# Retention and feed-forward as one program, with normalisation by pairs of tiles and scores one chunk ahead

## The edit

The two programs become one, `first_stages`. Normalisation runs by pairs of tiles (`PairNorm`), the pairs entered as soon as their tiles are ready, inside the chunk loop and the feed-forward loop. LoRA operands are loaded first, on ScalarE's queue; four LoRA products are made ahead of the projections and four inside the chunk loop, each copied out of PSUM by ScalarE. GpSimd takes over the gains (`gains`), the sum of weights and LoRA (`weights_full`) and the low parts (`weights_low`) from VectorE, inside the loop, and does `prepare_first` behind them. TensorE makes chunk c+1's scores and chunk c+2's projection between chunk c's cross and inner products; the state alternates between two copies, and its update comes ahead of the chunk's output.

```diff
+class PairNorm:
...
+    def dve_moments(self, dve, t):
+        dve.bn_stats(self.stats[:, t, :], self.x[:, t, :]).then_inc(self.s_stats, 1)
+        dve.wait_ge(self.s_stats, t + 1)
+        dve.bn_aggr(self.mv[:, t, :], self.stats[:, t, :]).then_inc(self.s_mv, 1)
+    def pool_power(self, pool):
+        pool.memset(self.power[:], -0.5).then_inc(self.s_rstd, 1)
+    def pool_rstd(self, pool, p):
+        cols = slice(2 * p, 2 * p + 2)
+        pool.wait_ge(self.s_mv, 2 * p + 2)
+        pool.tensor_scalar(self.var[:, cols], self.mv[:, cols, 1], LN_EPS, None, ALU.add).then_inc(self.s_rstd, 1)
+        pool.wait_ge(self.s_rstd, 2 * p + 2)
+        pool.tensor_tensor(self.rstd[:, cols], self.var[:, cols], self.power[:, cols], ALU.pow).then_inc(self.s_rstd, 1)
+    def dve_scale(self, dve, t):
+        dve.wait_ge(self.s_rstd, 2 * (t // 2) + 3)
+        dve.tensor_scalar(self.x[:, t, :], self.x[:, t, :], self.mv[:, t, 0:1], self.rstd[:, t:t + 1],
+                          ALU.subtract, ALU.mult).then_inc(self.s_x, 1)
+    def bank(self, p):
+        return self.banks[p].rearrange("p (k q) -> p k q", k=KD)
+    def tensor(self, pe, p):
+        pe.wait_ge(self.s_x, 2 * p + 2)
+        for j in range(2):
+            for k in range(KD):
+                last = pe.transpose(self.bank(p)[:, k, j * P:(j + 1) * P], self.x[:, 2 * p + j, k * P:(k + 1) * P],
+                                    self.ident)
+        last.then_inc(self.s_tr, 1)
+    def scalar_hi(self, act, p):
+        act.wait_ge(self.s_tr, p + 1)
+        act.activation(self.xT_h[:, :, 2 * p * P:(2 * p + 2) * P], self.bank(p), ACT.Copy).then_inc(self.s_hi, 1)
+    def dve_lo(self, dve, p):
+        cols = slice(2 * p * P, (2 * p + 2) * P)
+        dve.wait_ge(self.s_hi, p + 1)
+        dve.tensor_tensor(self.xT_l[:, :, cols], self.bank(p), self.xT_h[:, :, cols].bitcast(F32), ALU.subtract)\
+           .then_inc(self.s_lo, 1)
 class FfnOperands:
-    N_LOADS = 2 * (1 + 2 + 2) + 2
...
+    def load_lora(self, act, d):
+        for j, name in enumerate(("up", "down")):
+            act.dma_start(self.lora_a[j][:], d[f"f_{name}_a"]).then_inc(self.lora_loaded, 16)
+            act.dma_start(self.lora_b[j][:], d[f"f_{name}_b"]).then_inc(self.lora_loaded, 16)
...
-            dve.wait_ge(self.loaded, 16 * self.N_LOADS)
+            dve.wait_ge(self.loaded[0], 16 * 3)
+        if n == 4:
+            dve.wait_ge(self.loaded[1], 16 * 5)
...
+def first_stages(nc, ps, x_tok, xT_h, xT_l, ident, ffn, operands, results, spent, d):
...
+        rnorm = PairNorm(nc, ctx, "rn", x_tok, xT_h, xT_l, ident, [ps[:, b, :] for b in (0, 1, 7, 6)], spent)
+        fnorm = PairNorm(nc, ctx, "fn", x_tok, xT_h, xT_l, ident, [ps[:, b, :] for b in (0, 1, 7, 6)], spent)
...
+            state = sb("state", [P, 2, 2, P])
+            fresh = sb("fresh", [P, D])
+            with nc.sbuf_tensor("r_xT", [P, KD, S], F32) as xT:
+                pass
+            aT = sb("aT", [P, 2, 4, 2, P])
+        sb = lambda n, s, dt=F32: ctx.enter_context(nc.sbuf_tensor(f"f_{n}", s, dt))
+        w, b_up, b_down, piece = ffn.scale, ffn.b_up, ffn.b_down, ffn.piece
+        w_h = [operands.wset_h[:, 1, :, :], sb("w1h", [P, FT, D], F32R)]
+        w_l = [operands.wset_l[:, 1, :, :], sb("w1l", [P, FT, D], F32R)]
...
+        EARLY = ffn.EARLY
+        LATE = {3 + n - EARLY: n for n in range(EARLY, 8)}
+        ROWS_Q = HALF // P
...
             ffn.load(sp, d)
             operands.load_first(sp, d)
+            results.clear(sp, d)
...
+            pe.wait_ge(ffn.lora_loaded, 16 * 4)
+            for n in range(EARLY):
+                ffn.lora(pe, ps[:, 2 + n, :], n)
             pe.wait_ge(wqk_lo, 1)
...
+                if c - 2 in LATE:
+                    pe.wait_ge(ffn.lora_done, LATE[c - 2] + 1)
...
                     pe.wait_ge(qkT_done, 8)
+                    pe.wait_ge(ffn.lora_done, EARLY)
...
             for c in range(NT):
-                pe.wait_ge(kg_done, c + 1)
                 pe.wait_ge(kv_done, 2 * c + 2)
-                if c >= 1:
-                    pe.wait_ge(fresh_done, c)
-                for g in range(2):
-                    last = pe.matmul(ps[:, 7, g * P:(g + 1) * P], kg[:, c % 2, g * P:(g + 1) * P],
-                                     kv[:, c % 2, D + g * P:D + (g + 1) * P], start=True, stop=True)
-                last.then_inc(state_mm, 1)
+                if c in LATE:
+                    ffn.lora(pe, ps[:, c % 2, :], LATE[c])
+                if c + 1 < NT:
+                    pe.wait_ge(kg_done, c + 1)
+                    if c >= 1:
+                        pe.wait_ge(fresh_done, c)
+                    for g in range(2):
+                        last = pe.matmul(ps[:, 7, g * P:(g + 1) * P], kg[:, c % 2, g * P:(g + 1) * P],
+                                         kv[:, c % 2, D + g * P:D + (g + 1) * P], start=True, stop=True)
+                    last.then_inc(state_mm, 1)
                 pe.wait_ge(qg_done, c + 1)
                 pe.wait_ge(state_done, c + 1)
-                pe.wait_ge(aT_done, c + 1)
                 if c >= 1:
                     pe.wait_ge(out_done, c)
                 for g in range(2):
-                    pe.matmul(ps[:, 6, g * P:(g + 1) * P], qgT[:, c % 2, g, :], state[:, g, :],
+                    pe.matmul(ps[:, 6, g * P:(g + 1) * P], qgT[:, c % 2, g, :], state[:, c % 2, g, :],
                               start=(g == 0), stop=False, skip_group_check=True)
+                if c + 1 < NT:
+                    scores(c + 1)
+                if c + 2 < NT:
+                    project(c + 2)
+                if c + 2 == NT:
+                    pe.wait_ge(kv_done, 2 * NT)
+                    pe.wait_ge(ffn.lora_done, 8)
+                    rnorm.tensor(pe, 0)
+                    rnorm.tensor(pe, 1)
+                pe.wait_ge(aT_done, c + 1)
                 for h in range(RH):
                     last = pe.matmul(ps[:, 6, h * RD:(h + 1) * RD], aT[:, c % 2, h % 4, h // 4, :],
                                      kv[:, c % 2, D + h * RD:D + (h + 1) * RD], start=False,
                                      stop=(h == RH - 1), skip_group_check=True)
                 last.then_inc(out_mm, 1)
...
-            norm.tensor(pe)
+            pe.wait_ge(fresh_done, NT - 1)
+            rnorm.tensor(pe, 2)
+            pe.wait_ge(w_lo, 4)
+            for th in range(NHALF):
+                pe.wait_ge(rnorm.s_lo, 2 * th + 2)
+                for f in range(FT):
+                    n = th * FT + f
+                    if n >= 2:
+                        pe.wait_ge(relu_done, n - 1)
+                    for k in range(KD):
+                        cols = slice(th * HALF, (th + 1) * HALF)
+                        last = split_matmul(pe, ps[:, 2 + n % 2, :], w_h[0][:, k, f * P:(f + 1) * P],
+                                            w_l[0][:, k, f * P:(f + 1) * P], xT_h[:, k, cols], xT_l[:, k, cols],
+                                            k == 0, k == KD - 1)
+                    last.then_inc(up_mm, 1)
+                    if n == 2:
+                        pe.wait_ge(out_done, NT)
+                        rnorm.tensor(pe, 3)
+                if th == 1:
+                    fnorm.tensor(pe, 0)
+                    fnorm.tensor(pe, 1)
+                pe.wait_ge(w_lo, 8)
+                for q in range(ROWS_Q):
+                    n = th * ROWS_Q + q
+                    if n >= 2:
+                        pe.wait_ge(sum_done, n - 1)
+                    for f in range(FT):
+                        if q == 0:
+                            pe.wait_ge(hid_lo, th * FT + f + 1)
+                        last = split_matmul(pe, ps[:, 4 + n % 2, 0:D], hid_h[:, f, q * P:(q + 1) * P],
+                                            hid_l[:, f, q * P:(q + 1) * P], w_h[1][:, f, :], w_l[1][:, f, :],
+                                            f == 0, f == FT - 1)
+                    last.then_inc(down_mm, 1)
+            fnorm.tensor(pe, 2)
+            fnorm.tensor(pe, 3)
...
+            ffn.load_lora(act, d)
...
+            def lora_copy(n, bank):
+                act.wait_ge(ffn.lora_mm, n + 1)
+                if n >= EARLY:
+                    act.wait_ge(w_full, n - EARLY + 1)
+                act.activation(ffn.lora_w[:, n % EARLY, :], bank, ACT.Copy).then_inc(ffn.lora_done, 1)
+            def weights_hi(n):
+                act.wait_ge(w_full, n + 1)
+                act.activation(piece(n, w_h), piece(n, w), ACT.Copy).then_inc(w_hi, 1)
+            for n in range(EARLY):
+                lora_copy(n, ps[:, 2 + n, :])
...
-            norm.scalar_hi(act)
+            for c in range(1, NT - 1):
+                if c in LATE:
+                    lora_copy(LATE[c], ps[:, c % 2, :])
+                if c - 1 < 4:
+                    weights_hi(c - 1)
+            for p in range(3):
+                rnorm.scalar_hi(act, p)
+            act.wait_ge(up_mm, 1)
+            for n in range(NHALF * FT):
```

(165 more changed lines are left out.)

127 lines of the change are left out of this document (19 added, 108 removed).

## The computation

```python
# retention, 8 heads of 32, gamma g per head; a scan over chunks
def step(Sstate, qkv):
    attn = einsum('bhid,bhjd->bhij', qi, ki) * D            # scores times decay
    inner = einsum('bhij,bhjd->bhid', attn, vi)
    cross = einsum('bhid,bhde->bhie', qi * cross_scale, Sstate)
    S_new = chunk_decay * Sstate + einsum('bhjd,bhje->bhde', ki * kv_scale, vi)
    return S_new, inner + cross
x = layernorm(x + retention(x))
# feed-forward, 256 -> 1024 -> 256, 4-bit weights plus LoRA of rank 16
y1 = x1 @ dequant4bit(w_up_q, w_up_scale).T + b_up + x1 @ w_up_lora_a @ w_up_lora_b
y2 = relu(y1) @ dequant4bit(w_down_q, w_down_scale).T + b_down + x2 @ w_down_lora_a @ w_down_lora_b
x = layernorm(x + y2)
```

## The kernel as it stood

| | before |
|---|---|
| median of 3 runs | 1166.74 us (1164.79 to 1167.05) |
| profiled execution | 1168.29 us, its span 1166.3 us |
| TensorE matmul busy | 1049.8 us (90%) |
| VectorE, ScalarE, GpSimd busy | 788.7, 608.4, 577.3 us |
| mean granted TensorE clock | 0.939 of full |

### Profiler output for the unedited kernel

How to read it: one execution, slowest core, us unless ns; L and a number is a source line. 1 busy time by engine, 2 the same in 40 slices (tenths; PEclk the granted TensorE clock), 3 DMA queues, 4 the chain that set the end, 5 groups by cost and what they waited for, 6 DMA issues and landing times. The chain is left out here.

```text
span 1166.3 us, 23016 instructions
## 1 busy us (share of the span) xinstructions
PE 1049.8 (90%) x6380; PEld 914.3 (78%) x6380; DVE 788.7 (68%) x1851; ACT 608.4 (52%) x1777; POOL 577.3 (50%) x638
## 2 busy tenths in 40 slices
PE   6888976999999999899999989999999998679990
PEld 4765875888888888788888878888888887569980
DVE  2866755776767777576777657677776775455676
ACT  3003223665666666566666656666656664136541
POOL 0520015555567466556756655665656453145076
PEclk9875987999999999999999999999999999569995
DMA  9505310102002011200201220020010101189982
GB/s 284 143 1 178 107 55 1 28 20 73 20 19 57 27 20 32 63 20 19 62 22 20 45 50 20 19 64 19 20 28 20 28 20 28 47 297 401 403 279 85
DMA packets 55338, 91.71 MB, mean 79 GB/s; under 512 B 15104, under 2 KB 33536, under 8 KB 54048
## 3 DMA queue, kind: packets, MB, share of 16 engines
q1 hardware_dynamic: 41904, 72.40, 20.8%
q10 hardware_dynamic: 10224, 9.31, 2.3%
q0 software_dynamic: 3072, 8.39, 2.2%
HBM read 79.59 MB, written 18.74 MB: 84 GB/s over the span
## 5 line engine op out<-in xcount | busy, mean ns | idle before, releaser
L945 ACT ACTIVATE a_probs<-ps,a_nbias 128x128 f32<-128x128 f32 (+7 forms) x256 | 192.8, 753 | 156.2 <-DVE a_nbias L1059 154.9
L1059 DVE CUSTOM_DVE_ANT_0 ps<-ps,a_mask,a_nqrs 128x128 f32<-128x128 f32 (+7 forms) x256 | 206.8, 822 | 62.4 <-issue 38.0
L1071 DVE TENSOR_TENSOR a_pT_l<-ps,a_pT_h 128x512 fp32r<-128x512 f32 x288 | 185.2, 685 | 92.5 <-ACT a_pT_h L955 92.4
L817 POOL TENSOR_TENSOR a_qsum<-a_qrot 128x512 f32<-128x512 f32 x64 | 82.1, 1283 | 233.9 <-DVE a_qrot L709 233.9
L955 ACT ACTIVATE a_pT_h<-ps 128x512 fp32r<-128x512 f32 x288 | 159.8, 620 | 11.2 <-PE ps L1216 10.4
L1216 PE MATMUL ps<-ident,a_probs 128*128 128x128 f32 x1152 | 154.9, 274 | 4.7 <-DVE a_pT_l L1071 3.7
L55 PE MATMUL ps<-a_kT_h,a_qT_h 128*128 128x512 f32 (+3 forms) x384 | 132.8, 346 | 14.1 <-issue 4.7
L1216 PEld LDWEIGHTS ps<-ident,a_probs 128*128 128x128 f32 x1152 | 130.2, 140 | 18.0 <-DVE a_pT_l L1071 7.9
L56 PE MATMUL ps<-a_kT_l,a_qT_h 128*128 128x512 f32 (+3 forms) x384 | 133.6, 348 | 0.0
L57 PE MATMUL ps<-a_kT_h,a_qT_l 128*128 128x512 f32 (+3 forms) x384 | 133.3, 347 | 0.0
L55 PE MATMUL ps<-a_pT_h,a_v_h 128*128 128x512 f32 x288 | 126.2, 438 | 0.0
(11 more groups left out here) (266 smaller groups left out, 2480.4 us busy)
## 6 DMA issues: line engine op xcount, KB each, us to landing
m_w<-in_m_w SPq DMA_DIRECT2D x63, 384.0 KB, 14.8
a_recip<-recip_rows SPq DMA_DIRECT2D x64, 256.0 KB, 3.7
a_wset<-in_a_wset SPq DMA_DIRECT2D x8, 1024.0 KB, 6.0
y_rows<-in_c_zero SPq DMA_DIRECT2D x1, 8064.0 KB, 27.6
y_rows<-m_yb ACTq DMA_DIRECT2D x63, 128.0 KB
r_xT<-in_xT SPq DMA_DIRECT2D x1, 1024.0 KB, 5.7
x_tok<-in_x SPq DMA_DIRECT2D x1, 1024.0 KB, 9.5
f_quant<-in_f_up_q SPq DMA_DIRECT2D x1, 1024.0 KB, 12.0
```

Of the source, the lines that this page charges most:

```text
L817: pool.tensor_tensor(qsum[:], qrot[:, 0, :], qrot[:, 1, :], ALU.add).then_inc(q_sum, 1)
L945: act.activation(probs[:, s % 2, h, 0:L], score_bank(s, h), ACT.Exp, scale=-1.0, bias=nbias[:, s % 2, h:h + 1], accum_out=total[:, s % 2, ...
L1059: dve.tensor_tensor_reduce(out=score_bank(s, hh), in0=score_bank(s, hh), in1=mask[:, S - L:S], scale=nqrs[:, s % 2, hh:hh + 1], scalar=-MA ...
L1071: dve.tensor_tensor(pT_l[:, u % FBUF, :], turn_bank(("p", s, kt)), pT_h[:, u % FBUF, :].bitcast(F32), ALU.subtract).then_inc(pT_lo, 1)
```

## On the chip

New time over old: 0.9854, so faster.

The changed kernel took 1148.19 us (median of 4 runs, 1146.92 to 1154.01) against 1166.87 us (the kernel before, now 4 runs): ratio 0.9854, 95% interval 0.9817 to 0.989, 18.7 us faster. The time is inside the predicted range and 10.7 us above its centre. The profiled execution took 1147.04 us, its span 1145.2 us.

The account below looks back on a forecast made before the run. The prediction took the order of work, with no engine full, to bound the first 166 us. Its terms, -10 + 2 - 22 - 2.3 + 3 = -29.3 us, led from 1166.7 to 1137.5 us, range 1124 to 1152 us.

Parts of the forecast that it names:

- The gap: Between chunk loop and up products, 24.1 us: nearly all done earlier or by pairs, about 2 us stay, 22 us saved.
- The chunk loop: Layer 0's last five chunks: about 6 us a chunk expected, 10 us saved, less 2 us for LoRA products.
- The 8.0 us a chunk: Last five chunks before the change: 39.8 us in all, after GpSimd starts its tables and state updates slow.
- the lost wait: In the chunk loop: the new order takes out the wait for the decayed scores; no separate size given.
- The end of feed-forward: After feed-forward, 10.3 us: only the last pair's chain and block change remain, about 8 us, 2.3 us saved.
- the give-back: Under the feed-forward loop: GpSimd's tables and weight splits run where VectorE nearly fills an up product's time, 3 us lost.

## Looking back

### Why the prediction was right on the side and too large in the sum

The main cause of the faster time is that the gap between the last retention output and the first up product was closed: 24.0 us before, 0.5 us after. With the LoRA products and the weight sums and splits put back behind the chunk loop, and all else kept, the gap was 17.75 us and the kernel took 1156.97 us, a ratio of 0.9927 to the kernel before against 0.9854 with the change. That is 0.0073 x 1167 = 8.5 of the 18.7 us, net of what this early work costs and saves elsewhere. No single run splits up the other 10.2 us; the traces show a shorter chunk loop and a shorter end of feed-forward, against a later start and a slower feed-forward.

- The gap, forecast to shrink by 22 us: 23.5 us in the traces. This term held. Normalisation by pairs, which the forecast counted in it as gain, only moved: with retention's normalisation wholly behind the loop the gap was 5.5 us longer and feed-forward 5.3 us shorter.
- The chunk loop, forecast to save 10 us less 2 us for LoRA products: 57.55 to 49.87 us, 7.7 us saved. The size held in part by luck: two amounts in it were off and offset each other. The four LoRA products kept TensorE busy for 4.5 us of the loop, not 2, and with all LoRA products and weight sums out of it the loop took 43.13 us, 6.7 us less (granted clock 0.97 against 0.90). In turn the idle time of TensorE in the loop fell by 9.3 us, from 11.1 to 1.8 us, and the granted clock rose from 0.86 to 0.90. The 8.0 us a chunk that the forecast laid to GpSimd were not GpSimd's alone: it was done at 63.8 us in the kernel before, and the last two chunks still took 6.7 and 6.9 us, against 5.7 us early on, at a granted clock of 0.70 and 0.80 instead of 1.00. The forecast gave the new order on TensorE as the reason for the lost wait; TensorE's wait for the decayed scores did fall from 11.1 to 0.3 us, but with the outputs put back ahead of the next scores it stayed at 0.3 us and the loop took 47.6 us (granted clock 0.96 against 0.90). So the new order isn't the reason. What is left as reason is on VectorE: the gains gone to GpSimd, the decayed scores ahead of the output sum, the early state update. These were not tried one by one, so which of them counts stays open.
- The end of feed-forward, forecast to save 2.3 us: 10.28 to 5.70 us, 4.6 us saved.
- The step that failed is the give-back. It was put at 3 us, for GpSimd's tables and splits under feed-forward, and measured 12.0 us (47.85 to 59.83 us from first up to last down product). For the tables and splits themselves 3 us was near: with them taken away, the first half's down products fell from 15.17 to 11.50 us, their time before the change, and feed-forward by 2.9 us in all. What the forecast put at nothing is the normalisation that now stands inside the feed-forward loop, where VectorE already filled most of the time of an up product (12.31 of 13.65 us in the first eight before). With retention's normalisation wholly behind the chunk loop, feed-forward was 5.3 us shorter; with TensorE's transposes inside feed-forward placed later, 1.35 us. With tables and splits away, retention's normalisation out of feed-forward and the transposes of its own first pairs later, it took 49.21 us. The trace of the changed kernel agrees: TensorE is idle for 8.8 us of the stretch, 0.2 us before. It waits 4.6 us for scaled tiles to transpose, 3.2 us for low parts of hidden tiles that GpSimd's tables held up, and 1.0 us for a hidden tile. The other 3.4 us are busy time, the transposes among it, at a granted clock of 0.94 against 0.96.
- The forecast left out a cost at the start. Four LoRA products occupy TensorE from 8.92 to 16.04 us, as long as they did behind the loop before (7.19 us in either kernel); the projections began at 10.84 us before. The first key and value tile came 4.35 us later; with the products moved behind the loop, but their loads still first, it came 1.03 us later than before.

In sum: the forecast had -29.3 us (which from 1166.7 us makes 1137.4, not 1137.5). Against it, the give-back was 9.0 us and the start 4.35 us worse, the end 2.3 us and the gap 1.5 us better, the loop 0.3 us worse: -19.4 us, which is the traces' difference at attention's first product. Outside layer 0 nothing was forecast and 1.7 us was found, less than the spread of the runs.

The blocking reads as a lock: the low parts of two hidden tiles took 3.67 us (1.48 us before), and the second ended 0.56 us behind GpSimd's table product, which had begun at 100.88 us and ran 2.79 us. The rectified sum, which reads its tile from PSUM, kept 0.75 us beside GpSimd's tables. The scalings, which read one tile from SBUF, did not escape: two took 1.67 us at 87.56 us beside a low part of the weights on GpSimd, and 0.73 us at 78.73 us with GpSimd idle. The Trainium skill, SBUF — State Buffer, section "Who interferes with whom", says that a VectorE instruction with two SBUF inputs contends with a GpSimd instruction that reads SBUF, and calls this contention an exclusive lock, in which the order of issue decides who is blocked. The traces agree: the low part has two SBUF inputs and ended only behind the table product; with the tables and splits gone it took 0.68 us.

### What to carry to other kernels

Work moved off the critical path is placed beside something: read, at its new place, how full the engines there are and with which of them it shares a path into SBUF, and charge it by the longest operation it can put in front of another, not by its average. Where a loop already fills VectorE in step with TensorE, a few scalings and a long GpSimd operation each cost TensorE whole stalls. A reorder that looks like the point of a change (here the scores one chunk ahead) is to be taken out alone before the gain is given to it.

### What the runs showed that was not expected

- The granted clock in the chunk loop differs from one kernel to another where TensorE has about the same work. It was 0.91 and 0.82 over the loop's later two thirds in the changed kernel, 1.00 and 0.98 with the outputs first, and 0.61 over 17.5 us with normalisation behind the loop. The records of TensorE's waits did not show what it hangs on, and it moves the loop by several us: the runs of that last kernel spread from 1143.58 to 1155.12 us. Comparisons of whole times below 0.5% are therefore weak here, and the stretches of the traces carry the argument.
- With GpSimd's tables and splits away from feed-forward, a part of feed-forward that was not touched, the second half's down products, grew from 13.92 to 15.42 us, with a granted clock of 0.89 instead of 1.00 in it and TensorE idle for 1.72 us in both: a third of the 4.4 us gained earlier was lost again.
